# A bounds check on the gathers of a graph layer, with padding rows numbered past the table

**Profile.** The page is one execution under the profiler, slowest core; times in us unless marked ns, Lnnn a source line. Parts: engine busy times, 40 slices in busy tenths (PEclk is TensorE's granted clock), DMA queues, the critical chain, the costliest instruction groups (busy, mean ns, idle before and its releaser), DMA issues.

```text
span 3097.6 us, 37702 instructions
## 1 busy us (share of the span) xinstructions
PE 2346.6 (76%) x5750; PEld 985.9 (32%) x5751; DVE 1980.5 (64%) x5271; ACT 742.2 (24%) x2045; POOL 1955.7 (63%) x2010
## 2 busy tenths in 40 slices
PE   0384889888888789865888888888888843378871
PEld 0142333333333333321222222222222213346661
DVE  8976555555555555548777777777777768774445
ACT  9561000000000000003333333333333325312220
POOL 0004777777777777756777777777777744237771
PEclk9995565555665655557999999999999985569996
DMA  5003333333333333355333333333333363213338
GB/s 157 0 33 104 104 105 105 103 105 104 104 104 105 105 104 104 104 81 166 105 105 105 105 105 105 105 105 105 105 105 104 105 102 122 81 44 100 101 99 271
DMA packets 163945, 323.88 MB, mean 105 GB/s; under 512 B 38288, under 2 KB 100431, under 8 KB 163920
## 3 DMA queue, kind: packets, MB, share of 16 engines
q0 software_dynamic: 94848, 259.12, 30.4%
q1 hardware_dynamic: 69072, 64.51, 6.4%
HBM read 283.68 MB, written 39.83 MB: 104 GB/s over the span
## 4 chain that ended last, share of the span: by engine, by line
POOL 36%; issue 21%; PE 17%; DMA 12%; DVE 9%; ACT 3%; DVEq 1%; POOLq 0%; SPq 0%; ACTq 0%
POOL ring L420 35%; PE ps L1262 11%; DMA ring<-xw_rows,stage 6%; DMA ring<-x_rows,stage 4%; DVE ring L775 3%; ACT ring L512 2%; PE ps L1335 1%; PE ps L1223 1%; PE ps L1224 1%; DMA ring<-pick_rows 1%; DMA ring<-h_rows,stage 1%; PE ps L1324 1%; DVE ring L980 1%; POOL pick_rows L483 1%; DVE big L1025 0%
## 5 line engine op out<-in xcount | busy, mean ns | idle before, releaser
L1262 PE MATMUL ps<-ring,onehot 128*128 128x257 f32 (+1 forms) x3520 | 1930.9, 646 | 348.5 <-DMA ring<-xw_rows,stage 101.5
L888 DVE TENSOR_TENSOR rows<-rows,ps 128x257 f32 (+1 forms) x1760 | 978.3, 556 | 870.2 <-PE ps L1262 836.2
L1262 PEld LDWEIGHTS ps<-ring,onehot 128*128 128x128 f32 x3520 | 676.9, 238 | 1602.1 <-ACT ring L598 827.9
L420 POOL DMA_INDIRECT ring<-xw_rows,stage x880 | 838.1, 952 | 532.6 <-ACT stage L588 264.9
L420 POOL DMA_INDIRECT ring<-h_rows,stage x880 | 832.3, 946 | 273.1 <-issue 265.9
L598 ACT ACTIVATE ring<-ring 128x256 f32<-128x256 f32 x880 | 366.0, 416 | 742.3 <-DMA ring<-h_rows,stage 741.6
L874 DVE TENSOR_SCALAR onehot<-iota_row,erow 128x128 f32<-128x128 f32 x1792 | 517.8, 290 | 0.1
L588 ACT COPY stage<-idx_i 128x8 int32 (+1 forms) x220 | 41.4, 189 | 1076.9 <-DMA ring<-xw_rows,stage 1072.1
L775 DVE TENSOR_TENSOR ring<-ring 128x512 f32<-128x512 f32 (+2 forms) x298 | 170.5, 614 | 5.2
L465 POOL DMA_INDIRECT ring<-x_rows,stage x108 | 108.5, 1005 | 100.8 <-ACT stage L681 76.4
L483 POOL DMA_INDIRECT pick_rows<-ring,stage x108 | 107.6, 997 | 35.4 <-issue 31.4
(11 more groups left out here) (182 smaller groups left out, 1132.1 us busy)
## 6 DMA issues: line engine op xcount, KB each, us to landing
ring<-xw_rows,stage POOLq DMA_INDIRECT x880, 2.7
ring<-h_rows,stage POOLq DMA_INDIRECT x880, 2.7
ring<-pick_rows SPq DMA_DIRECT2D x14, 896.0 KB, 8.8
xw_rows<-rows SPq DMA_DIRECT2D x1, 6272.0 KB, 19.8
h_rows<-rows SPq DMA_DIRECT2D x7, 896.0 KB, 4.3
x_rows<-ring SPq DMA_DIRECT2D x7, 896.0 KB, 4.0
rows<-in_x SPq DMA_DIRECT2D x6, 896.0 KB, 11.0
ring<-h_rows SPq DMA_DIRECT2D x6, 896.0 KB, 6.7
```

The source lines that it names most:

```text
L420: pool.indirect_dma_start(ring[:, slot, 0:D], None, table, bass.IndirectOffsetOnAxis(ap=stage[:, h, c:c + 1], axis=0))\
L888: v.tensor_tensor(row, row, bank[(GROUP * h + c) % ACC_BUFS][:, 0:width], ALU.add).then_inc(added, 1)
L1262: mm(bank[s % ACC_BUFS][:, 0:width], onehot[:, s // GROUP, s % GROUP, :], ring[:, s, 0:width], start=True, stop=True).then_inc(mult_done, 1)
```

**Old kernel.**

| what | value |
|---|---|
| median of 3 runs | 3097.95 us (3097.7 to 3099.9) |
| profiled execution | 3099.36 us, its span 3097.6 us |
| busy: PE, DVE, POOL, ACT | 76%, 64%, 63%, 24% of the span |
| first edge pass, first gather to last add | 268.8 to 1388.9 us |
| second edge pass, first gather to last add | 1417.0 to 2531.7 us |
| gather, issue to landing, median | 2.7 us |
| second pass, per chunk: ACT square, PE matmul pair, DVE add | 0.42, 1.12, 0.69 us |
| idle between two gathers on POOL, put down to issue | 0.30 us |

**Task.**

```python
def gnn(X, edge_index, W_root, W_neigh, b):     # X = layernorm(x)
    row, col = (edge_index[0], edge_index[1])
    deg = jax.ops.segment_sum(ones, row, num_segments=n)
    denom = jnp.maximum(deg, 1.0)[:, None]
    neigh_sum = jax.ops.segment_sum(X[col], row, num_segments=n)
    H = jax.nn.relu(X @ W_root + neigh_sum / denom @ W_neigh + b)
    diffs = jnp.abs(H[row] - H[col]) ** 2
    gg = jax.ops.segment_sum(diffs, row, num_segments=n) / denom
    return jnp.tanh(gg)
x = x + gnn(layernorm(x), edge_index, ...)
x = x + moe(layernorm(x))                       # 8 experts, top 2, 256 -> 256 -> 256
```

**Modification.** Padding edges get 8191 as source node in place of 0, the largest value of the 13-bit field. The gathers of both passes get a bounds check at 6271, the last row of the table, and leave out rows beyond it without an error, so that a slot keeps what it held in such rows. A part of the ring that nothing writes before the first gather is set to zero at the start.

```diff
-KEY_LAST = KEY_BASE | 63 << (NODE_BITS + 1 + LANE_BITS)
+NO_NODE = (1 << NODE_BITS) - 1
+KEY_LAST = KEY_BASE | 63 << (NODE_BITS + 1 + LANE_BITS) | NO_NODE
...
         assert o <= TURN * 2 * D
+        never_written = rflat[:, o:TURN * 2 * D]
...
             step(pool.memset(zero_col[:, :], 0.0))
+            step(pool.memset(never_written, 0.0))
...
                         pool.indirect_dma_start(ring[:, slot, 0:D], None, table,
-                                                bass.IndirectOffsetOnAxis(ap=stage[:, h, c:c + 1], axis=0))\
+                                                bass.IndirectOffsetOnAxis(ap=stage[:, h, c:c + 1], axis=0),
+                                                bounds_check=BLOCKS * P - 1, oob_is_err=False)\
                             .then_inc(gathered[slot], 16)
...
-            step(v.tensor_scalar(pad_i[:, :], pad_i[:, :], NODE_BITS + 1 + LANE_BITS, KEY_BASE,
+            step(v.tensor_scalar(pad_i[:, :], pad_i[:, :], NODE_BITS + 1 + LANE_BITS, KEY_BASE | NO_NODE,
                                  ALU.logical_shift_left, ALU.bitwise_or))
```

**Estimate beforehand.** GpSimd's 1760 gathers were taken to bound both passes, their time unchanged. From 3098 us, some 19 us gained at the pass ends, with the memset free, gave most likely 3079 us, 8 times in 10 between 3045 and 3150.

**Outcome.** New time over old: 1.0253, so slower.

The changed kernel takes 3177.20 us (3177.03 to 3177.62, 3 runs) against 3097.95 us before: a ratio of 1.0253, 95% interval 1.0232 to 1.0273. It is 79 us slower. Its profiled execution took 3177.20 us, with a span of 3175.5 us.

A forecast was written before the change was run, and what follows sets the result against it.

The forecast's parts named there:

- Who paces the passes: In both edge passes GpSimd's successive gathers set the pace: 1.25 us each, 1760 times, about 2200 of 3098 us.
- The gather's own time taken as unchanged: On GpSimd in both passes, a gather with rows in bounds takes as long as before, 0.95 us; no added cost.
- strongest way to a slower kernel: Check, skipping or register load lengthens GpSimd's gather turns: 50 ns each gives about 3167 us; slower by over 0.2%: 0.35.
- A register load as the carrier of the cost: On GpSimd, a register load between two gathers might add time; gain gone from 11 ns per gather.
- Wholly skipped chunks may get shorter: At the pass ends, GpSimd's gathers for chunks of padding only may even take less time; no size given.
- The gain at the pass ends: At each pass's end, padding-only chunks no longer land late, giving back 9 to 10 us per pass, some 19 us.
- Fewer bytes inside the passes buy nothing: During the passes transfers have room (DMA share 0.37), so not fetching padding rows gains nothing there.
- The added memset is off the sort's chain and costs nothing: Before the first gather, the extra memset runs off the sort's chain and adds no time.

**Why the prediction was wrong.**

**Who paces the passes: right.** GpSimd issues 1760 gathers in a row, 0.95 us each with 0.30 us between, and everything else waits for them. The forecast priced each nanosecond per gather at 1.76 us of kernel time, and that held: 99.8 us more busy time on the gathers stretched the two passes by 100.2 us from first to last gather start.

**The gather's own time taken as unchanged: this step failed.** The forecast took it that rows in bounds cost nothing more, since an index must be turned into an address either way. A gather became 52 ns longer in the median, 998 ns where it had been 946, and 57 ns in the mean, which 1760 times is 99.8 us. This is the main cause of the result, and the term for it in the forecast's sum was nothing. With the check alone, and no index beyond the bound, the kernel took 3201.86 us against 3104.39 us on the same chip, 97.5 us slower. With the same bound and an index beyond it an error in place of a row left out, it took 3219.08 us against 3095.50 us on another chip, so the cost comes with giving a bound, in either mode. Why a bound costs that time stays open, and so does why about a quarter of the second pass's gathers (226 of 880) grew by more than the rest. The forecast had named added work on each gather as its strongest way to a slower kernel, with a break-even at 11 ns and 3167 us at 50 ns; it gave that 0.35, where no row of the trace before could price it. Left unpriced, a cost that is multiplied by 1760 on the path should have decided the odds, and the 8 in 10 range up to 3150 us did not hold even the price worked out for that case.

**A register load as the carrier of the cost: possible, but not it.** A MOVE of 29 ns did appear for each gather. With the bound in a register written once it disappeared, and the gathers stayed at 998 ns and the kernel at 3181.59 us, a ratio of 1.0249 to the kernel before.

**Wholly skipped chunks may get shorter: they don't.** The last 26 gathers of the second pass move nothing (0 GB/s), and they still take 998 ns on GpSimd in the median and land 2.1 us after issue. GpSimd's time for a gather did not depend on how many rows it fetched. The Trainium skill, in "DMA: Bandwidth & Descriptors", section "SWDGE vs HWDGE vs iDMA", says that for transfers issued from GpSimd one of its cores computes the descriptor bytes in software. The 998 ns for which GpSimd itself was busy with each gather agree with that; no run here shows which part of that work the bound lengthens.

**The gain at the pass ends: right in mechanism, a little small in size.** The forecast read from a DMA share that rose from 0.37 to 0.90 at a falling rate that the last chunks, all 128 rows of them node 0, were slow to land, and put 9 to 10 us a pass on it, 19 us in all. Measured were 11.0 and 10.9 us, 21.9 us, as the last add now ends 4.1 and 4.6 us after the last gather's start where the forecast allowed about 6. With the padding spread over different nodes instead and no check, the kernel took 3084.23 us against 3104.39 us, 20 us less with the same bytes moved.

**Fewer bytes inside the passes buy nothing: right.** With the check alone and nothing left out, 259.12 MB went through GpSimd's queue, and the first and last gather starts of the two passes lay 1152.1 and 1156.1 us apart; with the whole change it was 246.09 MB, and 1150.0 and 1154.2 us. The 2 us a pass are GpSimd's own time: its gathers were busy for 885.4 and 889.4 us there, and for 883.0 and 887.2 us here. The check's cost and the gain at the pass ends together are +97.5 - 20.2 = 77.3 us by the two separate runs (the check alone, and the spread padding), and the change measured 79 us.

**The added memset is off the sort's chain and costs nothing: wrong by half a microsecond.** It takes 0.47 us on GpSimd, ahead of the identity matrix whose completion VectorE awaits before it prepares the keys. VectorE goes on at 4.61 us where it was 4.08 us, and its sort is still behind at 165 us (the same instruction starts at 165.51 us, before at 164.93). The first gather starts at 269.8 us, where it was 268.8 us. So 1 us of the 79 lies ahead of the passes, some 0.55 us of it the memset's; where the rest comes from wasn't tried.

**What to carry to other kernels.**

Where GpSimd issues indirect DMAs back to back and paces a loop, count what each one costs, not what it moves: leaving rows out saved 13 MB and gained time only at the loop's end, and giving the gathers a bound cost about 55 ns each. If padding rows slow the DMA engines because they all name one row, give them different existing rows while the indices are made; here that gained 20 us with no cost per gather. And before forecasting an instruction's new option as free, multiply its break-even by the count: here 11 ns times 1760.

**What the runs showed of the hardware.**

- An indirect DMA of 128 rows of 1 KB keeps GpSimd busy in the median for 946 to 949 ns without a bound, 998 to 1002 ns with a bound that leaves rows out, and 1012 ns with a bound beyond which an index is an error. How many rows are left out makes no difference beyond 4 ns: 998 ns with all 128, 998 ns over the passes of the changed kernel, 1002 ns in the run without a row to leave out.
- With a bound, about a quarter of the second pass's gathers take over 1010 ns (226 of 880 in the changed kernel, 2 before). No run shows why.
- A register MOVE of 29 ns in GpSimd's queue before each gather is hidden behind the gather ahead of it: with the MOVEs taken out, a gather still took 998 ns.
- Gathers whose 128 indices all name one row run at about 80 GB/s with the DMA engines 0.90 busy, where gathers of different rows run at 105 GB/s with 0.37. At the pace of one gather in 1.25 us the former fall behind (up to 13.2 us from issue to landing), and the latter don't (2.7 us).
- In the first pass the granted clock of TensorE was 0.59 in the mean from 600 to 1000 us before, and 0.50, the lower of its two levels (1.2 GHz), in the same stretch after, with PE busy for 343 and 362 us. It cost next to nothing in either: of GpSimd's idle time between gathers in this stretch 2.4 us were put down to PE before, and 0.6 us after. In the second pass, from 1600 to 2400 us, the clock was 1.00 in both.
